# Shared expert in pieces of four token tiles, with two pauses among the row scatters and a sixth pair of second projections ahead of the slots

## The chip, the cores and the metric

The kernel runs on one core of a Trainium2 chip. The metric is the time of one execution on the device, in microseconds (us). The engines are TensorE (PE), VectorE (DVE), ScalarE (ACT), GpSimd (POOL) and SyncE (SP, which only issues DMAs here).

## What is computed

32 sequences of 64 tokens with 256 features (2048 tokens) go through a cross attention without projections and a feed-forward layer with 8 routed experts (top 2) and a shared one. All is float32.

```python
x = x + _L0_xattn_ref(_layernorm(x, axis=-1), ctx_2048, ctx_2048)
x = x + _L0_ffn_ref(_layernorm(x, axis=-1), gate_w, gate_bias, shared_gw, shared_dw, up_w, down_w)
...
yg = xf @ shared_gw.T                       # 256 -> 2 * 352
y, g = jnp.split(yg, 2, axis=-1)
shared = jax.nn.silu(g) * y @ shared_dw.T   # 352 -> 256
...
for e in range(N_EXPERTS):                  # up_w[e]: 256 -> 2 * 176, down_w[e]: 176 -> 256
    out = out + h @ down_w[e].T * we[:, None]
```

## The kernel before

The 2048 tokens are 16 tiles (NT) of 128. Every engine's program is written out by hand, and the engines meet through semaphores; each engine carries its instructions out in the order in which they are written. There are three stages.

**Attention, steps p = -3 to 15.** Step p handles tile p. `z`, the second layernorm's result, follows it: at step p TensorE transposes tile p-3 and computes the gate logits of tile p-4 (`z_bank`), ScalarE copies the transposed tile to `zTh` (`from_z_bank`), and VectorE computes its low part `zTl` (`z_low`, line 724). So this work still runs in steps 16 to 19. Every product of float32 values that needs its accuracy is made of three matmuls, high by high, high by low and low by high (`three`, lines 975 to 977). Routing is done in batches of four tiles: VectorE's `route_scores`, `route_pick`, TensorE's `ranks` between, VectorE's `rows`; the last batch's run at steps 19, 20, 21 and 21, and `slot_counts`, `slot_starts` and `slot_table` at 22, 23 and 24.

**Shared expert, steps 16 to 32.** The shared expert's first projection gives 2 x 352 features, in three chunks (128, 128, 96 rows) of each half. A piece n is one chunk (n % 3) of one group (n // 3) of GT = 2 tiles, 256 tokens: TensorE makes both halves in one bank of PSUM (`shared_up`, 12 matmuls of 256 columns), ScalarE takes a tanh of the gate half into `s_sg` (`Silu` from piece 17 on), VectorE makes the product `s_hm` in two operations (lines 821, 822; one with `Silu`, line 825). Piece n uses bank n % 3, so it waits for the product of piece n-3. `shared_down(t)` is the second projection of one tile (three float32 products of 256 columns, six matmul instructions in the profile), and `shared_add` adds it to `x_all`. At step p the engines handle piece p-16: TensorE ahead of `z_bank(p)`, ScalarE at the end of its step, VectorE one step later, behind its `z_low`. 17 pieces and the second projections of tiles 0 to 9 come ahead of the slots; piece 17 comes into slot 0, piece 18 into slot step 40. Meanwhile POOL scatters rows of `z_all` to `slot_rows` in HBM, sorted by expert: 32 indirect DMAs, 8 in the steps and 24 behind them (`SEND_LATER`, line 523). SyncE waits until all 32 have landed (line 378) and then loads the rows of the slots, three ahead.

**Slots, s = 0 to 41, and the end.** 39 slots (128 rows of one expert each) go through transposes (line 1128), first projection (line 1145), transposes (1154) and second projection (1166 to 1171); POOL scatters each result to `expert_out`. When the last has landed, SyncE loads them back, sorted by token (`y_all`, five loads, line 392). On TensorE pieces 19 to 23 follow and the second projections of tiles 10 to 15, which are "folded": an identity matmul adds `x_all` (line 1071), and another one the weighed second expert result (`add_weighed`, line 1079), so that VectorE has one operation left for such a tile (line 948). The other tiles need line 948 and half of a wide add (line 956). ScalarE weighs the second result of every tile (line 655). Sixteen stores end the kernel.

Of the kernel before, what the change touches and what calls it, by code (L numbers as in the profile page):

```python
# [5 lines left out]
def xattn_moe_kernel(nc, x, ctx_kv, ctx_kvT, up_wT, down_wT, shared_upT, shared_dnT, gate_wT, gate_bias, out):  # L6
# [6 lines left out]
    S = 64  # L13
# [17 lines left out]
    GT = 2  # L31
# [11 lines left out]
    with ExitStack() as stack:  # L43
# [90 lines left out]
        s_sg = sb("s_sg", [P, 2, GN])  # L134
# [11 lines left out]
        leap = q[0:1, :, :].rearrange("p j d -> p (j d)")[:, 0:SLOTS * E].rearrange("p (s e) -> p s e", e=E)  # L146
        fidx = z_all[:, :, D + 1:D + 1 + K]
# [12 lines left out]
        s_gu = [bank[0], bank[1], bank[2]]  # L160
        s_dn = [bank[3][:, 0:D], bank[4][:, 0:D]]
        e_xt = [bank[6][:, 0:D], bank[3][:, 0:D]]
        late_gu = [bank[3], bank[6], bank[1]]
        late_dn = [bank[i][:, 0:D] for i in (0, 4, 2, 5, 7, 3)]
# [85 lines left out]
        PIECES = range(NG * SC + SC)  # L250


        PAUSE = SC * (NG - 2)
        EARLY, LATE = range(PAUSE), range(PAUSE, len(PIECES))

        STEPS = range(STEPS.start, NT + PAUSE - 1)

        def after(p):  # L260
            return p - NT if p >= NT else None


        DOWNS = {n: [] for n in PIECES}
        for t in range(NT):
            n = SC * (t // GT) + t % GT + SC + 1
            DOWNS[n - 1 if n == PAUSE - 1 else n].append(t)


        def gu(n):  # L270
            return bank[7] if n == PAUSE - 1 else (s_gu if n in EARLY else late_gu)[n % 3]

        EARLY_DOWNS = sum(len(DOWNS[n]) for n in EARLY)
        assert not DOWNS[PAUSE - 1]

        def dn(t):
            return late_dn[t - FOLDED[0]] if t in FOLDED else s_dn[t % 2]
# [5 lines left out]
        FOLDED = [t for n in LATE for t in DOWNS[n]]  # L283
        assert FOLDED == list(range(FOLDED[0], NT)) and FOLDED[0] % 2 == 0

        WEIGH_TO = [0, 0, 0, 2, 4, NT, NT, NT, NT]
        TAIL_TO = [0, 0, 0, 2, 4, 6, 8, 10, 10]
        assert len(TAIL_TO) == len(WEIGH_TO) == len(LATE)  # L290

        def tails_after(n, to=TAIL_TO):
            i = n - PAUSE
            return range(to[i - 1] if i else 0, to[i])
# [14 lines left out]
        def down_split(p):  # L309
            e = p - NT - NL - GT  # L310
            return e if 0 <= e < LAST else None
# [88 lines left out]
        def _(pool):  # L400
# [122 lines left out]
            for t, k in SEND_LATER:  # L523
                scatter(t, k)
# [9 lines left out]
        def _(act):  # L534
# [3 lines left out]
            def shared_piece(n):  # L538
                if n < NG * SC:
                    m = CHUNK[n % SC]  # L540
                    act.wait_ge(sup_done, n + 1)
                    if n >= 2:
                        act.wait_ge(shm_done, n - 1)
                    if n < PAUSE - 1:

                        nc.scalar.activation(s_sg[0:m, n % 2, :], gu(n)[0:m, 0:GN], ACT.Tanh,  # L546
                                             scale=0.5).then_inc(ssg_done, 1)
                    else:
                        nc.scalar.activation(s_sg[0:m, n % 2, :], gu(n)[0:m, 0:GN], ACT.Silu).then_inc(ssg_done, 1)
# [51 lines left out]
            for p in STEPS:  # L601
                if live(p):
                    exponentials(p, 0)
                    exponentials(p, 1)

                if up_split(p) is not None:
                    expert_high(up_split(p), False)
                if live(p + 2) or live(p - 2):
                    normalised(p - 1)
                from_z_bank(p)  # L610
                if 1 <= p < DC + 1:
                    act.wait_ge(sw_in, 16)
                    copy(suh[:, p - 1, :], su_raw[:, p - 1, :]).then_inc(sw_high, 1)
                if down_split(p) is not None:
                    expert_high(down_split(p), True)
                if after(p) is not None:
                    shared_piece(after(p))

            for s in ESTEPS:
# [7 lines left out]
                if s == 0:  # L627
                    shared_piece(PAUSE - 1)
# [28 lines left out]
            for n in LATE[1:]:  # L657
                shared_piece(n)
                for t in tails_after(n, WEIGH_TO):
                    weigh_second(t)  # L660

        @block.vector
        def _(dve):
# [148 lines left out]
            def shared_piece(n):  # L812
                if n < NG * SC:
                    m = CHUNK[n % SC]
                    dve.wait_ge(ssg_done, n + 1)
                    h = s_hm[0:m, n // SC % 2, n % SC, :]
                    if n % SC == 0 and n // SC >= 2:
                        dve.wait_ge(sdn_done, GT * (n // SC - 1))
                    g, u = gu(n)[0:m, 0:GN], gu(n)[0:m, GN:2 * GN]
                    if n < PAUSE - 1:  # L820
                        link(nc.vector.scalar_tensor_tensor(s_sg[0:m, n % 2, :], s_sg[0:m, n % 2, :], 1.0, u, ALU.add, ALU.mult))
                        nc.vector.scalar_tensor_tensor(h, s_sg[0:m, n % 2, :], 0.5, g,  # L822
                                                       ALU.mult, ALU.mult).then_inc(shm_done, 1)
                    else:
                        nc.vector.tensor_tensor(h, s_sg[0:m, n % 2, :], u, ALU.mult).then_inc(shm_done, 1)

                for t in (DOWNS.get(n - 1, []) if n != PAUSE - 1 else []) + (DOWNS[n] if n == PAUSE - 2 else []):
                    if t not in FOLDED:
                        shared_add(t)

            def shared_add(t):
                dve.wait_ge(sdn_done, t + 1)
                nc.vector.tensor_tensor(x_all[:, t, :], dn(t), x_all[:, t, :], ALU.add).then_inc(sacc_done, 1)  # L833
# [38 lines left out]
            for p in STEPS:  # L872
# [14 lines left out]
                if after(p):  # L887
                    shared_piece(after(p) - 1)
# [12 lines left out]
            shared_piece(PAUSE - 2)  # L901

            for s in ESTEPS:
# [11 lines left out]
                if s == 0:  # L915
                    shared_piece(PAUSE - 1)
# [47 lines left out]
            for n in LATE:  # L964
                shared_piece(n)
                tails(tails_after(n))
            tails(range(tails_after(LATE[-1]).stop, NT))
        @block.tensor
        def _(pe):
# [68 lines left out]
            def shared_up(g, c):  # L1038
                n, m = SC * g + c, CHUNK[c]
                if n == 0:  # L1040
                    pe.wait_ge(sw_low, DC)

                    pe.wait_ge(exp_done, B2 * NT)
                if n == PAUSE - 1:

                    pe.wait_ge(dest_done, len(BATCHES))
                    pe.wait_ge(count_done, 1)
                elif n >= 3:
                    pe.wait_ge(shm_done, n - 2)
                if c == 0:  # L1050
                    pe.wait_ge(zl_done, GT * (g + 1))
                t = slice(g * GN, (g + 1) * GN)
                for h in range(2):
                    f = slice(h * HS + c * P, h * HS + c * P + m)
                    last = three(gu(n)[0:m, h * GN:(h + 1) * GN],
                                 [(suh[:, d, f], sul[:, d, f], zTh[:, d, t], zTl[:, d, t]) for d in range(DC)])
                last.then_inc(sup_done, 1)

            def shared_down(t):
# [4 lines left out]
                if t in FOLDED:  # L1064

                    pe.wait_ge(ey_done, SLOTS if t >= FOLDED[4] else SLOTS - 1)
                elif t >= 2:
                    pe.wait_ge(sacc_done, t - 1)
# [12 lines left out]
            def shared_piece(n):  # L1081
                piece_up(n)
                piece_downs(n)

            def piece_up(n):
                if n < NG * SC:
                    shared_up(n // SC, n % SC)

            def piece_downs(n):
                for t in DOWNS[n]:  # L1090
                    shared_down(t)
# [7 lines left out]
            for p in STEPS:  # L1099
# [4 lines left out]
                if after(p) is not None:  # L1104
                    shared_piece(after(p))
# [15 lines left out]
            for s in ESTEPS:  # L1121
                if slot(s):
                    if s < 2:

                        pe.wait_ge(*((el_done, NT) if s == 0 else (sacc_done, EARLY_DOWNS)))
# [5 lines left out]
                if s == 0:  # L1131
                    shared_piece(PAUSE - 1)
                if slot(s - 1):
                    t, j = s - 1, (s - 1) % 2
                    if t < 2:

                        pe.wait_ge(shm_done, PAUSE - 1 if t else PAUSE - 2)
# [9 lines left out]
                if slot(s - 2):  # L1147
                    t = s - 2
                    pe.wait_ge(ehm_done, t + 1)
                    if t == 0:  # L1150
                        pe.wait_ge(hm_pad, 1)
                        pe.wait_ge(x1_done, NT)
# [4 lines left out]
                if slot(s - 3):  # L1157
# [3 lines left out]
                    if t == 0:  # L1161
                        pe.wait_ge(dn_low, LAST)
                        pe.wait_ge(shm_done, PAUSE)
# [8 lines left out]
                if s == SLOTS + 1:  # L1172
                    piece_up(LATE[0])

            piece_downs(LATE[0])
            for n in LATE[1:]:
                shared_piece(n)
# [46 lines left out]
```

## Time and profile before

| | us |
|---|---|
| runs before, median of 3 | 226.77 |
| lowest and highest | 224.56, 228.19 |
| the profiled execution | 224.95 |
| its span from first to last instruction | 223.2 |
| TensorE busy | 208.0 (93%) |
| VectorE busy | 163.5 (73%) |
| ScalarE busy | 130.7 (59%) |
| POOL busy | 115.1 (52%) |

The profile is of one execution. Times in its rows are counted from the start of the span. Matmuls are pipelined, so the distance between the starts of two matmuls tells what one costs, and the length of one is longer. The name at the right of "<-" in a row is what an instruction reads, the one at its left what it writes; "bank" is any of the eight banks of PSUM, "cr" holds the rows of the slots in the second stage.

### The profile page before, as it was taken

Reading aid. Unit: us, or ns where it says so; the run is one execution under the profiler, and the core shown is the slowest. Engines: PE = TensorE matmul, PEld = TensorE weight load, DVE = VectorE, ACT = ScalarE, POOL = GpSimd, SP = SyncE. Lnnn points to the kernel's source line nnn. Section 1 sums busy time; section 2 is a strip of 40 time slices with the busy share of each in tenths; the row PEclk is TensorE's granted clock in tenths of the full one; section 3 lists DMA queues with packets and bytes.
Section 4 is the critical chain, followed back from the end, with each engine's and each line's share of the span. In section 5 each row is a group of like instructions: output and inputs, shape, how many; then the busy total and the mean of one; then the engine's idle time right before and its main releaser. Section 6 shows DMA issues by size and latency. Waiting matters only on the chain.

```text
span 223.2 us, 5508 instructions
## 1 busy us (share of the span) xinstructions
PE 208.0 (93%) x1509; PEld 182.7 (82%) x1509; DVE 163.5 (73%) x615; ACT 130.7 (59%) x408; POOL 115.1 (52%) x163
## 2 busy tenths in 40 slices
PE   6995999799898999989999998999999999899993
PEld 6763676476576999979989888999999998889982
DVE  2577878999988687997456698777777677531684
ACT  3588999988674423331255765566666566441480
POOL 4458888587687677777101443454445534350000
PEclk9999999999999999999999999999999999999999
DMA  5889977699121132232223343444444534124997
GB/s 163 282 288 363 301 258 212 168 305 279 45 75 52 52 125 102 100 109 94 78 73 98 104 123 122 122 148 130 146 145 122 148 121 146 52 72 141 427 342 244
DMA packets 25597, 36.13 MB, mean 162 GB/s; under 512 B 5248, under 2 KB 20352, under 8 KB 25184
## 3 DMA queue, kind: packets, MB, share of 16 engines
q1 hardware_dynamic: 22160, 26.22, 38.1%
q0 software_dynamic: 3408, 9.57, 11.8%
q8 instruction: 13, 0.21, 0.4%
q14 instruction: 16, 0.13, 0.2%
HBM read 22.02 MB, written 13.75 MB: 160 GB/s over the span
## 4 chain that ended last, share of the span: by engine, by line
PE 56%; DVE 19%; ACT 13%; issue 6%; DMA 3%; POOL 2%; SPq 0%; DVEq 0%; ACTq 0%; POOLq 0%
PE bank L975 10%; PE bank L977 9%; PE bank L976 9%; PE bank L1073 8%; ACT att L570 7%; DVE nb L705 3%; PE bank L1128 3%; PE bank L1154 3%; PE bank L1166 2%; PE bank L1171 2%; DMA cr<-slot_rows 2%; PE bank L1170 2%; PE bank L1167 2%; PE bank L1168 2%; ACT q L583 1%
## 5 line engine op out<-in xcount | busy, mean ns | idle before, releaser
L529 POOL DMA_INDIRECT expert_out<-att,yi x39 | 37.5, 962 | 57.0 <-ACT att L536 57.0
L465 POOL DMA_INDIRECT slot_rows<-z_all,desti x32 | 32.9, 1027 | 9.3 <-issue 9.3
L975 PE MATMUL bank<-uph,xh 128*128 x78 | 28.7, 368 | 2.0 <-issue 1.1
L570 ACT ACTIVATE att<-bank,nb 128x256 f32<-128x256 f32 x64 | 29.5, 486 | 1.2 <-DVE nb L705 1.2
L975 PE MATMUL bank<-zTh,suh 128*128 128x256 f32 (+1 forms) x96 | 29.5, 307 | 0.0
L977 PE MATMUL bank<-zTh,sul 128*128 128x256 f32 (+1 forms) x96 | 27.0, 281 | 0.0
L976 PE MATMUL bank<-zTl,suh 128*128 128x256 f32 (+1 forms) x96 | 26.9, 281 | 0.0
L634 ACT ACTIVATE att<-bank 128x176 f32<-128x176 f32 x39 | 12.4, 318 | 23.8 <-PE bank L977 23.8
L976 PE MATMUL bank<-upl,xh 128*128 x78 | 25.2, 323 | 0.0
L977 PE MATMUL bank<-uph,xl 128*128 x78 | 25.1, 322 | 0.0
L1073 PE MATMUL bank<-sd,s_hm 128*128 128x256 f32 (+1 forms) x96 | 23.3, 380 | 0.9 <-DVE x_all L833 0.9
L705 DVE TENSOR_REDUCE nb<-bank 128x2 f32<-128x512 f32 x32 | 20.5, 684 | 2.6 <-PE bank L990 2.6
L1001 PE MATMUL bank<-att,vT 128*64 128x256 f32 x128 | 17.5, 392 | 5.1 <-POOL vT L490 5.0
L908 DVE TENSOR_TENSOR xl<-bank,xh 128x256 fp32r<-128x256 f32 x39 | 16.5, 424 | 7.7 <-ACT xh L536 7.6
L922 DVE TENSOR_TENSOR q<-att,bank 128x176 f32<-128x176 f32 x39 | 13.1, 337 | 12.3 <-ACT att L634 12.3
L1073 PEld LDWEIGHTS bank<-sd,s_hm 128*128 128x128 f32 (+1 forms) x96 | 17.6, 190 | 3.2 <-DVE s_hm L822 1.1
L536 ACT ACTIVATE att<-bank 128x256 f32<-128x256 f32 x39 | 15.0, 385 | 8.7 <-PE bank L1171 8.7
L478 POOL TENSOR_TENSOR rstd<-ve,mhalf 128x2 f32<-128x2 f32 (+1 forms) x20 | 12.9, 645 | 12.7 <-DVE ve L696 12.7
L546 ACT ACTIVATE s_sg<-bank 128x256 f32<-128x256 f32 (+1 forms) x17 | 6.5, 383 | 21.8 <-PE bank L977 18.3
L990 PE MATMUL bank<-q,cr 64*128 64x256 f32 x128 | 18.2, 403 | 0.5 <-ACT q L583 0.3
L975 PEld LDWEIGHTS bank<-uph,xh 128*128 128x128 f32 x78 | 14.7, 188 | 4.2 <-issue 3.9
L1095 PE MATMUL bank<-ident 128*128 128x128 f32 x100 | 16.5, 309 | 1.7 <-POOL ident L410 1.7
(141 smaller groups left out, 596.9 us busy)
## 6 DMA issues: line engine op xcount, KB each, us to landing
cr<-slot_rows SPq DMA_DIRECT2D x39, 136.0 KB, 2.1
y_all<-expert_out SPq DMA_DIRECT2D x3, 1024.0 KB, 9.1
upl_raw<-up_wT SPq DMA_DIRECT2D x8, 352.0 KB, 3.5
cr<-ctx_kv SPq DMA_DIRECT2D x16, 128.0 KB, 3.8
crT<-ctx_kvT SPq DMA_DIRECT2D x16, 128.0 KB, 3.0
dnl_raw<-down_wT SPq DMA_DIRECT2D x8, 256.0 KB, 4.6
out<-x_all SPq DMA_DIRECT2D x16, 128.0 KB, 2.3
x_all<-x SPq DMA_DIRECT2D x1, 1024.0 KB, 7.9
```

Of the source, the lines that this page charges most:

```text
L465: nc.gpsimd.indirect_dma_start(slot_rows, bass.IndirectOffsetOnAxis(ap=desti[:, k, t:t + 1], axis=0), z_all[:, t, :], None).then_inc(sent, 16)
L529: nc.gpsimd.indirect_dma_start(expert_out, bass.IndirectOffsetOnAxis(ap=yi[:, t:t + 1], axis=0), ys[t % 3], None).then_inc(y_out[t % 3], 16)
L570: last = nc.scalar.activation(att[:, j, m:m + D], ps_s[j][b][:, c * D:(c + 1) * D], ACT.Exp, bias=nb[:, j, n:n + 1], accum_out=rs[:, j, n: ...
L705: nc.vector.tensor_reduce(m[:, b, :], ps_s[j][b][:, :].rearrange("p (c d) -> p c d", c=DC), AX.X, ALU.max, negate=True).then_inc(nb_done, 1)
L908: nc.vector.tensor_tensor(xl[:, s % 2, :], e_xt[s % 2], xh[:, s % 2, :].bitcast(F32), ALU.subtract).then_inc(exl_done, 1)
L975: mm(o, ah, bh, start=(n == 0), stop=False)
L976: mm(o, ah, bl, start=False, stop=False)
L977: last = mm(o, al, bh, start=False, stop=(n == len(parts) - 1))
L990: last = mm(ps_s[j][b][:, c * D:(c + 1) * D], cr[r, k % NL, e], q[r, j, :], start=True, stop=True)
L1001: last = mm(ps_o[j][b * S:(b + 1) * S, :], vT[:, j, c, b, :], att[:, j, m:m + D], start=(c == 0), stop=(c == DC - 1))
L1073: last = mm(dn(t), s_hm[0:m, g % 2, c, s], sd[0:m, c, :], start=(c == 0 and t not in FOLDED), stop=(c == SC - 1 and t not in FOLDED))
L1095: mm(warm[j], ident[:], ident[:], start=(i == 0), stop=False, skip_group_check=True)
```

## The change

Groups of the shared expert have four tiles (GT = 4), so there are 12 pieces of 512 tokens instead of 24 of 256; a piece fills two banks, one for each half, and a matmul writes 512 columns. Ahead of the slots two pairs of banks are used in turn, so that piece n waits for the product of piece n-2. `s_sg` is laid over `crT`. The order of pieces and pairs of second projections ahead of the slots is written out (`AFTER`): nine pieces (the same work as 18 before) and six pairs (12 tiles, before 10). `Silu` begins with piece 8, the last ahead of the slots, and no piece is in slot 0. Adds take a pair at a time. Piece 9 is in slot step 40, pieces 10 and 11 come behind the slots, then the four folded tiles 12 to 15. All weighing and adding up comes behind piece 11 on VectorE and ScalarE. POOL waits for the first pair of second projections (`sdn_done` 2) before the ninth of its later scatters, and for the eighth piece (`sup_done` 8) before the seventeenth.

```diff
-    GT = 2
+    GT = 4
...
-        s_sg = sb("s_sg", [P, 2, GN])
...
+        s_sg = crT[:, :, :, :, :].rearrange("p n c b s -> p (n c b s)").rearrange("p (j t) -> p j t", j=2)
...
-        s_gu = [bank[0], bank[1], bank[2]]
-        s_dn = [bank[3][:, 0:D], bank[4][:, 0:D]]
+        s_gu = [(bank[0], bank[1]), (bank[2], bank[3])]
+        s_dn = [bank[4], bank[5]]
...
+        other_gu = {8: (bank[7], bank[2]), 9: (bank[3], bank[6]), 10: (bank[0], bank[1]), 11: (bank[4], bank[2])}
+        late_dn = [bank[i][:, 0:D] for i in (3, 6, 0, 1)]
...
+        AFTER = [("up", 0), ("up", 1), ("up", 2), ("up", 3), ("down", 0), ("up", 4), ("down", 1), ("up", 5), ("up", 6),
+                 ("up", 7), ("down", 2), ("up", 8), ("down", 3), ("down", 4), ("down", 5)]
+        PAIRS = 6
+        EARLY, LATE = range(9), range(9, NG * SC)
+        SILU = EARLY[-1]
+        STEPS = range(STEPS.start, NT + len(AFTER))
...
+        FOLDED = list(range(2 * PAIRS, NT))
...
+        WEIGH_TO = [0, 0, NT]
...
-            for t, k in SEND_LATER:
+            for i, (t, k) in enumerate(SEND_LATER):
+
+                if i == 8:
+                    pool.wait_ge(sdn_done, 2)
+                if i == 16:
+                    pool.wait_ge(sup_done, 8)
                 scatter(t, k)
...
+            def shared_add(j):
+
+                dve.wait_ge(sdn_done, 2 * j + 2)
+                x = x_all[:, 2 * j:2 * j + 2, :].rearrange("p t d -> p (t d)")
+                nc.vector.tensor_tensor(x, s_dn[j % 2][:, :], x, ALU.add).then_inc(sacc_done, 2)
...
-                if after(p):
-                    shared_piece(after(p) - 1)
+                kind, n = after(p - 1)
+                if kind == "up":
+                    shared_piece(n)
+                if kind == "down":
+                    shared_add(n)
                 routing(p)
...
-                if s == 0:
-                    shared_piece(PAUSE - 1)
...
             for n in LATE:
                 shared_piece(n)
-                tails(tails_after(n))
-            tails(range(tails_after(LATE[-1]).stop, NT))
+            tails(range(NT))
...
-                if n == PAUSE - 1:
+                if n == EARLY[-1]:
 
                     pe.wait_ge(dest_done, len(BATCHES))
                     pe.wait_ge(count_done, 1)
-                elif n >= 3:
-                    pe.wait_ge(shm_done, n - 2)
+                    pe.wait_ge(shm_done, n)
+                elif n == LATE[-1]:
+
+                    pe.wait_ge(ey_done, SLOTS - 1)
+                elif n >= 2:
+                    pe.wait_ge(shm_done, n - 1)
...
-                    last = three(gu(n)[0:m, h * GN:(h + 1) * GN],
+                    last = three(gu(n)[h][0:m, :],
...
+            def pair(j):
+                shared_down(2 * j)
+                shared_down(2 * j + 1)
...
-                if after(p) is not None:
-                    shared_piece(after(p))
+                kind, n = after(p)
+                if kind == "up":
+                    shared_up(n // SC, n % SC)
+                if kind == "down":
+                    pair(n)
                 z_bank(p)
...
-            piece_downs(LATE[0])
             for n in LATE[1:]:
-                shared_piece(n)
+                shared_up(n // SC, n % SC)
+            for t in FOLDED:
+                shared_down(t)
```

## Rows read from the trace of the kernel before

**Rows 1.** The page's 40 slices: TensorE's granted clock, in tenths.

```profile
PEclk9999999999999999999999999999999999999999
```

**Rows 2.** Busy time by stretches (start:end, length, each engine's busy us, clock, DMA).

```profile
71.00:113.20 42.20, 41.27 (x312) 39.26 (x311) 32.32 (x119) 12.33 (x33) 27.03 (x30) 1.00 0.27 95
113.20:199.60 86.40, 84.04 (x611) 80.33 (x610) 61.93 (x247) 52.31 (x160) 36.54 (x38) 1.00 0.39 117
199.60:223.20 23.60, 20.21 (x122) 18.21 (x120) 12.47 (x27) 8.78 (x22) 0.96 (x1) 1.00 0.78 279
```

**Rows 3.** Chain that ended last: start us, length us, what.

```profile
201.58 1.30 PE bank L1073 x6
...
217.69 2.64 DVE x_all L948 x6
```

**Rows 4.** TensorE's timeline (start us, length us, what), end of the shared stretch.

```profile
109.19 0.28 PE L975 MATMUL bank<-zTh,suh 128*128 128x256 f32 x1
...
110.49 0.29 PE L977 MATMUL bank<-zTh,sul 128*128 128x256 f32 x1
110.62 2.76 PE L1073 MATMUL bank<-sd,s_hm 128*128 128x256 f32 x12
113.22 0.38 PE L1128 MATMUL bank<-ident,cr 128*128 128x128 f32 x2
```

**Rows 5.** TensorE's timeline, first expert slot.

```profile
114.98 0.41 PE L975 MATMUL bank<-uph,xh 128*128 x1
115.23 0.32 PE L976 MATMUL bank<-upl,xh 128*128 x1
...
115.71 0.32 PE L976 MATMUL bank<-upl,xh 128*128 x1
```

**Rows 6.** TensorE's timeline, step 17 behind its piece.

```profile
74.77 0.17 PE L975 MATMUL bank<-gwh,zTh 128*128 128x8 f32 x1
...
75.35 0.44 PE L1021 MATMUL bank<-ident,z_all 128*128 128x128 f32 x2
...
75.84 0.34 PE L975 MATMUL bank<-zTh,suh 128*96 128x256 f32 x1
```

**Rows 7.** ScalarE's timeline: copy of tile 14, table load, weighing at the end.

```profile
75.90 0.38 ACT L536 ACTIVATE zTh<-bank 128x256 fp32r<-128x256 f32 x1
...
114.04 1.28 ACT L549 ACT_TABLE_LOAD   x1
...
216.46 1.70 ACT L655 ACTIVATE y_all<-y_all,wk 128x256 f32<-128x256 f32 x4 [0.83 <-DMA y_all<-expert_out]
```

**Rows 8.** VectorE's timeline: step 17, one wide operation, slot 0.

```profile
76.31 0.42 DVE L724 TENSOR_TENSOR zTl<-bank,zTh 128x256 fp32r<-128x256 f32 x1 [1.30 <-ACT zTh L536]
76.66 0.41 DVE L821 SCALAR_TENSOR_TENSOR s_sg<-s_sg,bank 128x256 f32<-128x256 f32 x1
77.10 0.42 DVE L822 SCALAR_TENSOR_TENSOR s_hm<-s_sg,bank 128x256 f32<-128x256 f32 x1
...
90.51 0.68 DVE L837 TENSOR_TENSOR dnl<-dnl_raw,dnh 128x512 fp32r<-128x512 f32 x1
...
114.05 0.43 DVE L908 TENSOR_TENSOR xl<-bank,xh 128x256 fp32r<-128x256 f32 x1 [0.21 <-ACT xh L536]
```

**Rows 9.** POOL's timeline: first and last of 24 later scatters.

```profile
75.33 1.04 POOL L465 DMA_INDIRECT slot_rows<-z_all,desti  x1 [0.50 <-issue]
...
105.89 0.96 POOL L465 DMA_INDIRECT slot_rows<-z_all,desti  x1 [0.30 <-issue]
```

**Rows 10.** SyncE's queue: issues of slot rows (39) and expert results (5).

```profile
109.38 78.59 SPq L386 DMA_DIRECT2D cr<-slot_rows  x39
203.25 2.36 SPq L392 DMA_DIRECT2D y_all<-expert_out  x5
```

**Rows 11.** The page's DMA issues: size of one, us to landing (median).

```profile
cr<-slot_rows SPq DMA_DIRECT2D x39, 136.0 KB, 2.1
```

**Rows 12.** Line 392, loads of expert results: time from issue to landing.

```profile
DMA to landing us min/median/max: 3.6/6.5/11.4
```

More of the change, by code:

```diff
@@ L309, in down_split @@
         def down_split(p):
-            e = p - NT - NL - GT
+            e = p - NT - NL - 2
             return e if 0 <= e < LAST else None
@@ L658, in _ @@
                 shared_piece(n)
-                for t in tails_after(n, WEIGH_TO):
+                for t in weighed_after(n):
                     weigh_second(t)
@@ L812, in shared_piece @@
             def shared_piece(n):
[L813 to L833, printed above, removed]
+                m = CHUNK[n % SC]
+                dve.wait_ge(ssg_done, n + 1)
+                h = s_hm[0:m, n // SC % 2, n % SC, :]
+                if n % SC == 0 and n // SC >= 2:
+                    dve.wait_ge(sdn_done, GT * (n // SC - 1))
+                g, u = [b[0:m, :] for b in gu(n)]
+                if n < SILU:
+                    link(nc.vector.scalar_tensor_tensor(s_sg[0:m, n % 2, :], s_sg[0:m, n % 2, :], 1.0, u, ALU.add, ALU.mult))
+                    nc.vector.scalar_tensor_tensor(h, s_sg[0:m, n % 2, :], 0.5, g,
+                                                   ALU.mult, ALU.mult).then_inc(shm_done, 1)
+                else:
+                    nc.vector.tensor_tensor(h, s_sg[0:m, n % 2, :], u, ALU.mult).then_inc(shm_done, 1)
+            def shared_add(j):
+                dve.wait_ge(sdn_done, 2 * j + 2)
+                x = x_all[:, 2 * j:2 * j + 2, :].rearrange("p t d -> p (t d)")
+                nc.vector.tensor_tensor(x, s_dn[j % 2][:, :], x, ALU.add).then_inc(sacc_done, 2)
             def down_low(e):
@@ L900, in _ @@
                     nc.vector.memset(hm[:, :, H:D], 0.0).then_inc(hm_pad, 1)
-            shared_piece(PAUSE - 2)
+            shared_add(AFTER[-1][1])
             for s in ESTEPS:
@@ L1063, in shared_down @@
                     pe.wait_ge(sd_in, 16)
[L1064 to L1068, printed above, removed]
+                if t not in FOLDED and t >= 4:
+                    pe.wait_ge(sacc_done, t // 2 * 2 - 2)
                 s = slice(i * P, (i + 1) * P)
@@ L1103, in _ @@
                     pe.wait_ge(const_done, 9)
-                if after(p) is not None:
-                    shared_piece(after(p))
+                kind, n = after(p)
+                if kind == "up":
+                    shared_up(n // SC, n % SC)
+                if kind == "down":
+                    pair(n)
                 z_bank(p)
@@ L1150, in _ @@
                     if t == 0:
+                        pe.wait_ge(sacc_done, 2 * PAIRS)
                         pe.wait_ge(hm_pad, 1)
```

70 lines of the change are left out of this document (20 added, 50 removed).

## The prediction

> **What bounds the kernel now.** I read the chain of work that ended last first, then the busy time by stretches, then TensorE's timeline in the two stretches that the change touches, and last the timelines of the engines that feed it.
>
> The change touches three stretches. From 71 to 113.2 us TensorE is busy for 41.27 of 42.20 us, from 113.2 to 199.6 (the expert slots) for 84.04 of 86.40, and behind them for 20.21 of 23.60; VectorE is far from full in all three [rows 2]. The chain runs through TensorE's second projections from 201.58 on and only then through six VectorE operations, 2.64 us together [rows 3]. So before the slots and inside them TensorE is the bound: what is put ahead of the slots delays all 39 of them one to one. The granted clock is full in every slice [rows 1], which is the 2.4 GHz level.
>
> Two things lie just under this bound. POOL's last row scatter starts at 105.89 and the first load of slot rows is issued at 109.38 [rows 9, 10], so 3.49 us lie between them; such a load lands after 2.1 us [rows 11], at 111.5. TensorE asks for it at 113.22 [rows 4]: the sends have 1.7 us to spare. At the end, five loads of the expert results are issued from 203.25 [rows 10]; the last, issued at about 205.0 (their 2.36 us less one issue), took 11.4 us [rows 12], so it landed at 216.4, and ScalarE could weigh the last four tiles only from 216.46 [rows 7].
>
> **Wider pieces.** In a first projection 11 matmul steps of 256 columns take 110.49 - 109.19 = 1.30 us, 0.118 each, 1.43 for the piece of twelve [rows 4]. An expert's matmul has 352 columns and takes (115.71 - 115.23)/3 = 0.16 [rows 5]. That is 0.042 us for 96 columns, 0.43 ns a column, and a fixed part of about 0.01. A 512-column matmul comes to 0.225 us, a piece to 2.70, against 2 x 1.43 = 2.86. Nine pieces ahead of the slots save 1.4 us and the three behind 0.5. Bounds: not under the 256-column 0.118, not over twice it, 0.236.
>
> The Trainium skill, "TensorE: Matmul & The Clock Gate", section "Back-to-back issue gap", gives about 131 ns for 512 columns in a stream of load and matmul pairs. By it a piece would be 1.6 us and the nine would save 11.6 instead of 1.4. The trace's step from 256 to 352 columns speaks against it; it is kept as a rival.
>
> **Sixth pair ahead.** A pair of second projections is 2.60 us [rows 4]. It moves in front of the slots: +2.6. Behind them it saves more, since its two tiles need no identity matmuls there, but that is only worth what the end can take (below).
>
> **Two banks in turn instead of three.** This is the largest term. Before, piece n waits for the product of piece n-3; now each wide piece fills a pair of banks and waits for that of n-2. In steps 17 and 18 TensorE still has attention tail work between pieces, and VectorE's order puts the low part of z (line 724) ahead of the piece's product. So piece 2 now waits for this: transposes of tile 14, ScalarE's copy, VectorE's low part, the two operations of piece 0. In the trace of before the transposes start at 75.35 [rows 6], the copy at 75.90 [rows 7], the low part at 76.31, the first operation at 76.66 [rows 8]: 1.31 us from transposes to product. The two operations are now 512 wide. A 512-wide VectorE operation takes 0.68 us [rows 8], so with the 0.04 to start the second, 1.40 us, and 0.1 for the semaphore. The chain is 1.31 + 1.40 + 0.1 = 2.8 us. Against it TensorE has 0.49 us of work left, from 75.35 to 75.84 (transposes and rank matmuls) [rows 6]. It waits 2.3 us. Before, this wait did not exist. The same holds for piece 3, which waits for piece 1 behind the low part of tile 15, without rank matmuls to cover (0.25 us): 2.5 us. Sum 4.8. Bounds: nothing if VectorE got piece 0 in earlier, which its written order excludes; 6 if semaphores cost more. The later pieces have a pair or another piece between them (2.6 or 2.7 us of cover against about 2.4 for activation and product); VectorE has routing and the slot table in there too, so I take one more wait of 0.5 ahead of piece 8, and drop the 1.1 us or so that TensorE waits in the stretch now (42.20 - 41.27 = 0.93 [rows 2]).
>
> When TensorE is ready for the slots: start 71.0 (the stretch of [rows 2]); nine pieces 24.3, six pairs 15.6, gate logits, transposes and ranks about 3.6 (74.77 to 75.84 is the longest of four, 1.07 [rows 6]); waits 5.3. This gives 119.8, against 113.22.
>
> **The pauses.** After eight later scatters POOL waits for the first pair, after sixteen for eight pieces. Behind the waits stand all later scatters, behind these SP's load of slot rows. By the walk: piece 1 ends at 77.3, 78.4 with logits and ranks; piece 2 starts at 80.7, piece 3 at 86.9, the pair ends at 92.8, piece 7 at 106.4. POOL's 24 later scatters take (105.89 - 75.33)/23 = 1.33 us each [rows 9], so eight are out by about 86 and the first pause costs 7 us, the second 3. Eight scatters are left at 106.7: the last starts at 116.0, SP issues at 116.0 + 3.49 = 119.5, rows land at 121.6. That is 1.8 us after TensorE is ready. A cost of the pauses themselves: 1.8, between 0 and 3.
>
> **Start of the slots.** Before, a piece of 96 rows filled TensorE while slot 0's rows were split, and the first expert matmul was at 114.98 [rows 5]. Now nothing fills it: from transposes (113.22) to the end of the low part (114.05 + 0.43) are 1.26 us [rows 4, 8], so 1.35. The table load of 1.28 us [rows 7] moves ahead and is hidden under the pairs; it was under that piece, so it gives little. First expert matmul at 121.6 + 1.35 = 123.0: **8.0 later**.
>
> **Behind the slots.** The piece put into the last slots is wide: 2.70 - 1.42 = +1.3, ahead of the last expert product, so the loads of y are issued at 203.25 + 8.0 + 1.3 = 212.5. TensorE has 4.9 us less work there (three pieces save 0.5, two tiles less 2 x 2.2). But the last y lands 13.2 us after the first issue: 225.7. Then four activations (1.70 for four [rows 7]), an identity matmul and VectorE's 0.44 (2.64 / 6 [rows 3]): VectorE ends 2.8 later, at 228.5. From its end at 220.33 (217.69 + 2.64) to the span's end are 2.87 us, so 231.4. Of the 4.9 only 1.1 is kept. VectorE alone, with twelve tiles of 0.79 (0.44 and half of a 0.69 wide add, an estimate from the 0.68 of [rows 8]) and four of 0.44 from the first landing at 216.1, gives 227.4, earlier.
>
> **Sum**: +8.0 +1.3 -1.1 = +8.2 us, on a profiled execution of 224.95 (span 223.2 and 1.75 around it): 233.2. The median of the runs lies 1.8 above that execution, by which it would be 235.0. I say 234.0.
>
> **Rivals.**
> 1. *The waits are there and the pauses hidden* (scatters closer than 1.33, or pieces later than I think): TensorE sets the start at 119.8, the first expert matmul comes at 121.2, total +6.4, 231.4. Same side; taken with the forecast.
> 2. *No wait at pieces 2 and 3.* For it: TensorE waits only 0.93 us in this stretch now [rows 2]. Against: the order of lines 724 and 821 in the trace, 76.31 and 76.66 [rows 8]. Then piece 7 ends 4.8 earlier and the sends with it: +3.4, 228.4 (230.2 by the median), within 2%. It decides where the two waits together are under 1.1 us: with 3.7 us less the total is at +4.5, the 2% line.
> 3. *Wide matmuls are much cheaper*, down to the lower bound of 0.118. Pieces 0 to 7 then gain up to 9 us on TensorE, but VectorE's own work (routing, table, products) holds piece 7 to some 100.5. Slots start 2.1 late, nothing is added behind them, and the end keeps 1.1: +1.0, 226.0, no change. The rule that stands beside this case is the one of "TensorE: Matmul & The Clock Gate" named above, in the Trainium skill.
> 4. *The end gives more.* TensorE's tail shrinks by 4.9 us, and if y landed in time all of it would count: +8.2 - 3.8 = +4.4, 229.4. The landing at 216.4 speaks against it [rows 7, 12].
> 5. *Worse*: the gaps of over 2 us on TensorE bring a lower granted clock, or VectorE's table work delays pieces 5 to 7 by more, 2 to 4 us further: 236 to 239. No such gap lies in the stretch now, so the trace can't exclude it; the full clock in all slices [rows 1] doesn't show it either.
>
> **How the numbers follow.** Forecast with rival 1: 0.62, its own range 230.5 to 237.5. Rival 2: 0.15, rival 3: 0.07, rival 4: 0.08, rival 5: 0.08. About 2% is what a measurement of this kernel tells from no change, here 222.2 to 231.3. Slower: nearly all of forecast and rival 5, 0.70. Same: rivals 2 to 4 for the most part, 0.25. Faster: 0.05, since even with every wait gone the y loads hold the end. The range, 228 to 238.5, leaves out rival 3 and the outer parts of 2 and 5.
>
> **What would show it.** TensorE idle for about 2.3 us before piece 2 and 2.5 before piece 3, released by the product at (old) line 822; 512-wide matmuls 0.225 us apart; POOL idle for 7 and 3 us; the last of the row scatters near 116, the first slot load near 119.5, first expert matmul near 123; y issued near 212.5; TensorE idle behind the slots while y lands; end at 231.4. I am wrong if piece 2 follows the ranks at once, or if the first expert matmul comes before 119.

## The result and the profile after

The changed kernel takes 240.18 us (median of 10 runs, 239.66 to 245.83) beside 224.93 us for the kernel before on the same chip: a ratio of 1.0676, 95% interval 1.064 to 1.0712. It is 6.8% or about 15 us slower, where 4% (234.0, at most 238.5) was forecast. One of the ten, 245.83, fell in a slower state of the chip (mean granted clock 0.937 against 0.950 to 0.964) and is not in the ratio. The profiled execution took 242.02 us with a span of 240.3, 17.1 us more than before (223.2).

The page's slices of the kernel after, to be read against [rows 1]:

```profile
PE   7879999898989678999995999899999999999755
...
PEclk9997999999988977999996799999999999999997
```

The granted clock is no longer full everywhere. Busy time of the kernel after by stretches (start:end, length, busy us of TensorE, its weight loads, VectorE, ScalarE and POOL with the number of instructions, granted clock, DMA share, GB/s), to be read against [rows 2]; the first, the second and the third stretch lie in the end of attention and in the shared stretch, the fifth in the first slots, the last at the end:

```profile
70.20:73.60 3.40, 3.40 (x14) 1.96 (x13) 3.12 (x23) 0.44 (x3) 2.83 (x5) 0.50 0.19 62
83.90:87.20 3.30, 3.30 (x10) 2.10 (x9) 0.00 (x0) 0.00 (x0) 1.61 (x2) 0.50 0.31 117
90.70:94.00 3.30, 3.26 (x8) 2.59 (x9) 1.26 (x2) 0.00 (x0) 0.00 (x0) 0.50 0.00 0
94.20:120.00 25.80, 25.80 (x126) 20.94 (x125) 19.64 (x59) 8.55 (x15) 13.34 (x14) 1.00 0.18 68
128.30:135.00 6.70, 5.50 (x21) 4.96 (x21) 2.21 (x9) 1.81 (x6) 0.00 (x0) 0.50 0.26 75
135.10:216.00 80.90, 79.37 (x571) 75.94 (x570) 59.30 (x236) 48.67 (x152) 36.47 (x38) 1.00 0.40 121
234.10:237.40 3.30, 3.30 (x8) 2.31 (x8) 1.69 (x4) 0.99 (x3) 0.00 (x0) 0.50 1.03 355
```

So in these five stretches TensorE ran at 1.2 GHz for 20 us, and once more in attention (from 19.0, 3.4 us). Behind the third of them, from 94.2 to 120, it was busy for all of 25.80 us, so the later pieces up to there did not wait. TensorE's timeline of the kernel after (start us, length us, what; in brackets the idle time before it and what ended it) has what it waited for ahead of pieces 2 and 3, in slot 0 and at the end:

```profile
82.98 0.48 PE L965 MATMUL bank<-zTh,suh 128*96 128x512 f32 x1 [2.12 <-DVE s_hm L814]
...
90.74 0.79 PE L965 MATMUL bank<-zTh,suh 128*128 128x512 f32 x1 [2.32 <-DVE s_hm L814]
...
127.93 0.41 PE L1115 MATMUL bank<-ident,cr 128*128 128x128 f32 x2 [2.23 <-DMA cr<-slot_rows]
129.22 0.66 PE L1115 MATMUL bank<-ident,cr 128*128 128x128 f32 x2 [0.87 <-DMA cr<-slot_rows]
130.20 0.66 PE L965 MATMUL bank<-uph,xh 128*128 x1 [0.32 <-issue]
...
233.95 3.68 PE L1071 MATMUL bank<-y_all,ident 128*128 128x256 f32 x8 [2.75 <-ACT y_all L647]
```

Each of these four waits of over 2 us is followed within a microsecond by a stretch at half the clock; the stretch at 70.2 has no such wait ahead of it. POOL's timeline of the kernel after, the two pauses (13.04 and 4.16 us of idle time, against 7 and 3 in the forecast) and the last scatter (against [rows 9]), and SyncE's queue (against [rows 10]):

```profile
98.85 0.96 POOL L454 DMA_INDIRECT slot_rows<-z_all,desti  x1 [13.04 <-PE bank L1065]
...
112.82 1.45 POOL L454 DMA_INDIRECT slot_rows<-z_all,desti  x1 [4.16 <-PE bank L967]
...
122.25 0.96 POOL L454 DMA_INDIRECT slot_rows<-z_all,desti  x1 [0.30 <-issue]
```

```profile
125.74 79.22 SPq L375 DMA_DIRECT2D cr<-slot_rows  x39
220.24 2.45 SPq L381 DMA_DIRECT2D y_all<-expert_out  x5
```

### The profile page after: what moved, and what is told of

Its sections match the earlier page's. It is cut to its first block, busy times and chain, and to the rows that moved or that the text cites. A ratio compares the mean times of both kernels' runs of the same rounds, so it can differ in the third digit from the quotient of the medians.

```text
span 240.3 us, 5152 instructions
## 1 busy us (share of the span) xinstructions
PE 216.0 (90%) x1357; PEld 179.2 (75%) x1357; DVE 162.6 (68%) x591; ACT 129.6 (54%) x396; POOL 114.0 (47%) x163
## 4 chain that ended last, share of the span: by engine, by line
issue 27%; PE 19%; POOL 19%; DVE 12%; DMA 11%; ACT 7%; SPq 4%; POOLq 0%; DVEq 0%; ACTq 0%
POOL expert_out L523 15%; DMA y_all<-expert_out 5%; ACT att L563 5%; PE bank L965 4%; PE bank L966 4%; PE bank L967 4%; DVE nb L697 3%; POOL slot_rows L454 3%; DMA sul_raw<-shared_upT 3%; PE bank L1065 2%; PE bank L1071 2%; PE bank L991 1%; DVE zTl L716 1%; DMA slot_rows<-z_all,desti 1%; DMA expert_out<-att,yi 1%
## 5 line engine op out<-in xcount | busy, mean ns | idle before, releaser
L454 POOL DMA_INDIRECT slot_rows<-z_all,desti x32 | 32.0, 1001 | 25.9 <-PE bank L1065 13.0
L965 PE MATMUL bank<-zTh,suh 128*128 128x512 f32 (+1 forms) x48 | 21.4, 446 | 4.4 <-DVE s_hm L814 4.4
L1065 PE MATMUL bank<-sd,s_hm 128*128 128x256 f32 (+1 forms) x96 | 22.2, 380 | 0.0
L991 PE MATMUL bank<-att,vT 128*64 128x256 f32 x128 | 18.8, 416 | 3.5 <-POOL vT L479 3.4
L980 PE MATMUL bank<-q,cr 64*128 64x256 f32 x128 | 19.1, 419 | 1.7 <-issue 0.9
L530 ACT ACTIVATE xh<-bank 128x256 fp32r<-128x256 f32 x39 | 14.8, 381 | 10.6 <-PE bank L1115 10.5
L966 PE MATMUL bank<-zTl,suh 128*128 128x512 f32 (+1 forms) x48 | 20.3, 422 | 0.0
L967 PE MATMUL bank<-zTh,sul 128*128 128x512 f32 (+1 forms) x48 | 19.9, 415 | 0.0
L1115 PE MATMUL bank<-ident,cr 128*128 128x128 f32 x78 | 15.6, 283 | 3.1 <-DMA cr<-slot_rows 3.1
L980 PEld LDWEIGHTS bank<-q,cr 64*128 64x128 f32 x128 | 11.6, 194 | 8.8 <-issue 6.7
```

The source lines that it names most:

```text
L454: nc.gpsimd.indirect_dma_start(slot_rows, bass.IndirectOffsetOnAxis(ap=desti[:, k, t:t + 1], axis=0), z_all[:, t, :], None).then_inc(sent, 16)
L530: return nc.scalar.activation(o, i, ACT.Copy)
L965: mm(o, ah, bh, start=(n == 0), stop=False)
L966: mm(o, ah, bl, start=False, stop=False)
L967: last = mm(o, al, bh, start=False, stop=(n == len(parts) - 1))
L980: last = mm(ps_s[j][b][:, c * D:(c + 1) * D], cr[r, k % NL, e], q[r, j, :], start=True, stop=True)
```

## The experiments

Each ratio is to the kernel before, run beside it; the range behind it is its 95% interval, and an uncertainty of a difference is worked out from two such intervals. One per cent is 2.25 us. Line numbers are of the kernel that a row belongs to. The diffs are excerpts; `...` marks what is left out.

**e1: identity matmuls where TensorE waits.**

```diff
             def shared_up(g, c):
                 n, m = SC * g + c, CHUNK[c]
+                if n in FILLS:
+                    pe.wait_ge(x1_done, NT)
+                    keep_warm(FILLS[n], n % 2)
...
+            FILLS = {2: 7, 3: 8}
...
+            SLOT_FILL = 8
...
+                    if s == 0:
+                        pe.wait_ge(shm_done, 8)
+                        for i in range(SLOT_FILL):
+                            mm(bank[0][:, 0:P], ident[:], ident[:], start=(i == 0), stop=False, skip_group_check=True)
...
             for t in FOLDED:
                 shared_down(t)
+            keep_warm(10, 1)
```

> The changed kernel with identity matmuls of 128 columns (results not used) put on TensorE where it waits: 7 ahead of piece 2, 8 ahead of piece 3, 8 ahead of slot 0's transposes, 10 ahead of the weighed adds at the end. The waits themselves stay. Theory A, waits cost their own length and on top the lower granted clock that follows them: the mean clock goes from 0.95 to 0.99 or 1.00, pieces 2 and 3 start at about the same distance behind the ranks as now, and the time falls by 7 to 9 us (each window at 1.2 GHz lasts 3.4 us and costs half, and there are five of them behind the start of the shared stretch), to 231 to 233. Theory B, the clock falls for another reason (wide matmuls, the transfers): the clock stays at 0.95 to 0.96 and the time within 1 us.

Measured: 235.71 us, ratio 1.0464 (1.0368 to 1.0559). The profiled execution, with a span of 233.5 against 240.3, had the full clock; in the other two that the ratio rests on it was 0.993 and 0.999. TensorE's timeline of e1 (each filler matmul shows as two instructions):

```profile
79.25 1.81 PE L1082 MATMUL bank<-ident 128*128 128x128 f32 x14
81.52 0.47 PE L965 MATMUL bank<-zTh,suh 128*96 128x512 f32 x1 [0.46 <-DVE s_hm L814]
...
85.24 1.95 PE L1082 MATMUL bank<-ident 128*128 128x128 f32 x16
87.72 0.50 PE L965 MATMUL bank<-zTh,suh 128*128 128x512 f32 x1 [0.53 <-DVE s_hm L814]
```

The filler does nothing for the result and TensorE waits as long for the product, 1.81 + 0.46 and 1.95 + 0.53 us. Still the kernel is 4.8 us faster by the ratios, with an uncertainty of 2.3, and 6.8 by the two profiled executions, of which 1.5 lie ahead of piece 2 (81.52 against 82.98), where the two kernels have the same code. So theory A holds: the waits cost their length, and the lower clock comes on top. Theory B, that wide matmuls or transfers lower the clock, falls: both are still there. The gain is less than the 7 to 9 us expected.

**e2: a third pair of banks.**

```diff
-        s_gu = [(bank[0], bank[1]), (bank[2], bank[3])]
+        s_gu = [(bank[0], bank[1]), (bank[2], bank[3]), (bank[4], bank[5])]
...
-            return other_gu[n] if n in other_gu else s_gu[n % 2]
+            return other_gu[n] if n in other_gu else s_gu[n if n < 3 else (n - 3) % 2]
...
-                elif n >= 2:
+                elif n == 2:
+                    pe.wait_ge(x1_done, NT)
+                elif n in (3, 4):
+                    pe.wait_ge(shm_done, n - 2)
+                elif n >= 5:
                     pe.wait_ge(shm_done, n - 1)
...
-                        pe.wait_ge(shm_done, 7)
+                        pe.wait_ge(shm_done, 8)
```

> The changed kernel with a third pair of banks: piece 2 goes to banks 4 and 5 (free until the first second projections), pieces 3 to 7 to banks 0, 1 and 2, 3 in turn, so that pieces 3 and 4 wait for the product of piece n-3, as in the kernel before. Pauses and all else stay. Theory A: both waits (2.1 and 2.3 us) go and with them the two lower-clock windows at 83.8 and 90.7 us (1.7 each); piece 7 ends about 8 us earlier, and the scatters and slots, which hang on it, move with it: about 232. Theory C, the pauses set the time and not TensorE: the pauses hang on the same pieces, so the same here; what tells it apart is e3. If the waits only move to later pieces: a gain under 3 us.

Measured: 232.52 us, ratio 1.0344 (1.0279 to 1.0409). Both waits are gone and 7.5 us with them (1.0676 less 1.0344, of 225; uncertainty 1.7), as theory A had it. TensorE came to the end of its pairs at 117.4, 8.3 us earlier than in the kernel after, and the slots moved from 127.9 to 119.6. The wait for slot rows stayed, and so did the lower clock in the first slots.

**e3: no pauses**, in the changed kernel.

```diff
-                if i == 8:
-                    pool.wait_ge(sdn_done, 2)
-                if i == 16:
-                    pool.wait_ge(sup_done, 8)
```

> The changed kernel without POOL's two pauses. Theory A: the scatters end near 107, but TensorE is ready for the slots only at about 125.5, so slot 0's transposes come at 125.7 instead of 127.9, and the idle time there shrinks from 3.4 us to 1.3, which may spare the lower-clock windows at 128 to 135: a gain of 2 to 5 us, 235 to 238. Theory C, the pauses cost most of the loss: the first slot load is issued 16 us later than before because of them, so a gain of 10 us or more, under 231.

Measured: 235.55 us, ratio 1.047 (1.0384 to 1.0555), 4.6 us faster than with them (uncertainty 2.1). The first slot load is issued at 113.9 instead of 125.7, but slot 0 starts at 123.7: TensorE is late by itself. The pauses are not the bulk of the loss.

**e4: e2 and e3 together.**

> e2's third pair of banks and e3's missing pauses together: all that is left of the change is the wide pieces, the sixth pair, the new order and the late tails. Theory A: TensorE comes to slot 0 at about 115 to 116, the clock stays full, the span ends about 1.5 to 3 us behind that of the kernel before: 226 to 229. If the rest of the change is itself costly (the late tails, for one): 231 or more.

Measured: 228.5 us, ratio 1.0174 (1.0106 to 1.0242). The two edits give 5.0% together, 3.3% and 2.1% alone: within the intervals they add up. Busy time of e1, e3 and e4 in the shared stretch, in this order, one line of each kernel, with the clock behind POOL's busy time:

```profile
71.00:120.00 49.00, 48.01 (x260) 39.54 (x257) 31.08 (x100) 12.45 (x26) 26.87 (x30) 1.00 0.20 75
```

```profile
71.00:120.00 49.00, 44.57 (x213) 35.77 (x210) 29.89 (x97) 12.46 (x26) 26.48 (x30) 0.93 0.23 83
```

```profile
71.00:120.00 49.00, 47.87 (x243) 38.77 (x240) 31.96 (x103) 13.12 (x28) 26.30 (x29) 0.98 0.23 83
```

e3 keeps the waits ahead of pieces 2 and 3 (2.11 and 2.31 us) and with them a clock of 0.93 in this stretch. In e4 they are gone; its 0.98 is the rest of a stretch at 1.2 GHz that began in attention, at about 69.5.

**e5: the pauses alone, in the kernel before** (`sup_done` 16 there is the same work as 8 wide pieces).

```diff
-            for t, k in SEND_LATER:
+            for i, (t, k) in enumerate(SEND_LATER):
+                if i == 8:
+                    pool.wait_ge(sdn_done, 2)
+                if i == 16:
+                    pool.wait_ge(sup_done, 16)
                 scatter(t, k)
```

> The kernel before with POOL's two pauses alone: before the ninth later scatter it waits for two second projections, before the seventeenth for 16 pieces of 256 tokens (the same tokens and features as eight wide ones). The pieces' timing is that of before: the 16th piece ends at about 109, against a last scatter at 105.9 without pauses. Theory A: eight scatters then follow, the last starts near 118.5, the first slot load is issued near 122 (109.4 before), rows land near 124, while TensorE is ready at 113.2. A loss of 11 us plus one or two lower-clock windows: 236 to 241. So the pauses cost what the piece they hang on and eight scatters need behind TensorE's readiness: much here, 2 us in the changed kernel as it came late anyway. If POOL's waiting is hidden: within 2 us of before.

Measured: 237.58 us, ratio 1.0532 (1.0476 to 1.0587). POOL's timeline and SyncE's queue of e5, then its busy time by stretches:

```profile
86.46 0.96 POOL L465 DMA_INDIRECT slot_rows<-z_all,desti  x1 [0.98 <-PE bank L1077]
...
110.02 0.95 POOL L465 DMA_INDIRECT slot_rows<-z_all,desti  x1 [13.75 <-PE bank L981]
```

```profile
122.33 5.06 SPq L386 DMA_DIRECT2D cr<-slot_rows  x4
```

```profile
110.00:117.00 7.00, 3.77 (x22) 3.10 (x21) 2.86 (x7) 0.54 (x2) 5.46 (x6) 0.97 0.27 100
117.00:131.00 14.00, 6.42 (x29) 6.38 (x30) 2.14 (x8) 3.13 (x6) 2.19 (x3) 0.53 0.24 70
```

TensorE was idle for 10.8 us ahead of slot 0; the granted clock fell within that time, and it then ran at the lower level up to about 130. The loss is 12 us, as expected (11 and the lower clock). What a pause costs depends on who is late without it: 12 us here, where TensorE is ready at 113.8, 4.6 in the changed kernel, where it is ready only at 125.7.

**e6: five pairs ahead of the slots**, on e4.

```diff
-                 ("up", 7), ("down", 2), ("up", 8), ("down", 3), ("down", 4), ("down", 5)]
-        PAIRS = 6
+                 ("up", 7), ("down", 2), ("up", 8), ("down", 3), ("down", 4)]
+        PAIRS = 5
...
-        late_dn = [bank[i][:, 0:D] for i in (3, 6, 0, 1)]
+        late_dn = [bank[i][:, 0:D] for i in (5, 7, 3, 6, 0, 1)]
...
+                if t in FOLDED[1:2]:
+                    pe.wait_ge(ey_done, SLOTS)
```

> e4 (third pair of banks, no pauses) with five pairs of second projections ahead of the slots instead of six, and six folded tiles at the end. My term for the sixth pair: 2.6 us of TensorE ahead of the slots, nothing kept at the end, since the end hangs on the landing of the expert results. So 2.0 to 3.0 us faster than e4, and even with the kernel before within 1 us. Rival: the end pays for the two tiles (2 x 2.2 us more TensorE work there), no gain over e4.

Measured: 225.81 us, ratio 1.0009 (0.9977 to 1.0042), about 3.7 us faster than e4 with an uncertainty of some 1.7. That holds the 2.6 us of the pair and leaves no price at the end. With this the whole loss is undone: 7.5 us for the banks, 4.6 for the pauses and 3.7 for the pair are 15.8, against a loss of 15.2. What is left of the change, the wide pieces, their order and the late adds, comes out about even.

**e7 and e8: cover in slot 0; piece 9 behind the slots.** e7 (the first diff) is e4 with the sixth pair between slot 0's transposes and its first matmul and with e1's filler at the end; e8 also moves piece 9 (the second diff, on TensorE; ScalarE's part follows it).

```diff
-                 ("up", 7), ("down", 2), ("up", 8), ("down", 3), ("down", 4), ("down", 5)]
+                 ("up", 7), ("down", 2), ("up", 8), ("down", 3), ("down", 4)]
...
                     last.then_inc(ext_done, 1)
+                if s == 0:
+                    pair(5)
...
+            keep_warm(10, 1)
```

```diff
-                if s == SLOTS + 1:
-                    shared_up(LATE[0] // SC, 0)
-
-            for n in LATE[1:]:
+            for n in LATE:
```

> e4 with the sixth pair moved between the transposes and the first expert matmul of slot 0, where TensorE waits about 0.8 us for the low part (the kernel before had a piece there), and ten identity matmuls ahead of the weighed adds at the end, where TensorE waits 2.9 us and the granted clock falls. Expected: 0.8 to 1.3 us from the first, up to 1 us from the second: 1 to 2 us faster than e4, about 226.5 to 227.5 beside a before of 225.

> e7 with piece 9 behind the second projection of the last slot instead of in front of it. The load of the expert results, on which the end hangs, waits for that slot; a wide piece in front of it costs 2.7 us less the wait that it fills (about 0.9). Expected: the loads are issued 1.5 to 2 us earlier and the end comes as much earlier: 1.5 us faster than e7. If TensorE's own work sets the end: no gain.

Measured: e7 227.77 us, ratio 1.0068 (1.0028 to 1.0109); e8 225.9 us, 1.0038 (1.0002 to 1.0073). e7 gains 1.1% on e4 (2.4 us, uncertainty 1.8, where 1 to 2 were expected). e8 gains 0.3% on e7 by the ratios, less than the 1.5 us expected and inside the intervals. The profiled executions show more, loads of expert results issued at 202.6 instead of 206.8, but that of e7 was one of its longest (228.28, where its shortest took 225.68), and from its first expert matmul to these loads it took 4.3 us longer than e8 (90.1 against 85.8), of which the piece is 2.7. In e7 the chain ends with the last landing of expert results, in e8 with TensorE's own work (start us, length us, what):

```profile
214.78 1.30 PE bank L1065 x6
216.08 2.23 PE bank L1079 x20
218.31 0.45 PE bank L1071 x2
218.79 1.77 DVE x_all L935 x4
```

Line 1079 is the filler: once the results come earlier it stands on the path with 2.23 us. That takes back a part of the gain; how much is not shown for e8 itself.

**e9 and e12: what the runs point to, with and without the filler.** Both have the third pair of banks, no pauses, five pairs with the fifth in slot 0, and piece 9 behind the slots. e9 has the filler at the end too. There it goes into bank 5, in which the sum of tile 10 is still open, and the output of e9 lacks a part of that sum; the output of e12, the same kernel without the filler, has it. Only the time of e9 is used here.

> The pieces that the runs so far point to, together: wide pieces, third pair of banks, no pauses, five pairs ahead of the expert matmuls with the fifth of them between slot 0's transposes and its first matmul, piece 9 behind the last slot's second projection, ten identity matmuls ahead of the weighed adds. From e6 (even with before): 0.8 us less at slot 0, 1.5 to 2 us less at the end. Expected 223 to 224 beside a before of 225.4, a ratio of 0.99. If the end is set by TensorE with six folded tiles: no gain over e6.

> e9 without the ten identity matmuls ahead of the weighed adds. In e9 they stood on the path: with six folded tiles TensorE is busy to the end, and they added 2.2 us (217.13 to 219.36) ahead of the last adds. Expected 2 us faster than e9: a ratio of 0.995 to 0.998 to the kernel before, a gain of 0.5 to 1 us. If the landing of the expert results sets the end instead: even with e9.

Measured: e9 225.94 us, ratio 1.0062 (1.0042 to 1.0083); e12 223.24 us, ratio 0.991 (0.988 to 0.9941). The end of e9's chain and of e12's:

```profile
217.13 2.23 PE bank L1080 x20
219.37 0.45 PE bank L1072 x2
219.84 2.64 DVE x_all L934 x6
```

```profile
215.00 1.29 PE bank L1066 x6
216.29 0.45 PE bank L1072 x2
216.77 2.64 DVE x_all L934 x6
```

e9 missed: no gain over e6, since the filler stands on the path. Without it the same kernel is 0.9% faster than the kernel before, by 0.6 to 1.2%. That is 1.5% or 3.4 us less than e9, more than the 2 us expected; the filler's 2.23 us account for the larger part, and the rest stays open.

**e10: two banks in turn, alone, in the kernel before.**

```diff
-        s_gu = [bank[0], bank[1], bank[2]]
+        s_gu = [bank[0], bank[1]]
...
+                elif 2 <= n < PAUSE:
+                    pe.wait_ge(shm_done, n - 1)
                 elif n >= 3:
                     pe.wait_ge(shm_done, n - 2)
...
```

> The kernel before with its narrow pieces, but two banks in turn instead of three ahead of the slots: piece n waits for the product of piece n-2. Nothing else changes. My theory of the waits: the chain from the transposes over the low part to the product is as long as in the changed kernel less the wider operations (2.2 instead of 2.8 us), so piece 2 waits about 1.6 us and piece 3 about 1.8, and later pieces that follow one another directly wait a few tenths each: 3.5 to 6 us of waits, plus one or two lower-clock windows of 1.7: 229 to 233. Rival: with narrow pieces VectorE keeps up and the third bank was never needed: within 1 us of before.

Measured: 235.53 us, ratio 1.0501 (1.0472 to 1.053). TensorE's timeline of e10, the rows with a wait for the product:

```profile
78.96 0.36 PE L975 MATMUL bank<-zTh,suh 128*96 128x256 f32 x1 [1.58 <-DVE s_hm L822]
83.25 0.39 PE L975 MATMUL bank<-zTh,suh 128*128 128x256 f32 x1 [1.78 <-DVE s_hm L822]
...
96.14 0.39 PE L975 MATMUL bank<-zTh,suh 128*128 128x256 f32 x1 [0.26 <-DVE s_hm L822]
...
104.68 0.39 PE L975 MATMUL bank<-zTh,suh 128*128 128x256 f32 x1 [1.42 <-DVE s_hm L822]
```

The waits at pieces 2 and 3 are the 1.6 and 1.8 us expected, but the whole came out at 11 us instead of 4 to 9. The profiled execution, whose span is 8.5 us longer than that of before, has 5.0 us of these waits and a mean clock of 0.976, which is 5.6 us lost over the span. Of these 3.4 lie from 83.9 to 90.7 (6.8 us at 1.2 GHz), behind the first two waits, and 1.7 in attention, which the edit doesn't touch. So the waits and the clock behind them are the price; up to 1.7 us of it, an estimate from this one execution, are attention's.

**e11: e1 without pauses** (and without the filler ahead of slot 0).

> e1 (identity matmuls where TensorE waits ahead of pieces 2 and 3 and at the end) without the pauses and without the eight identity matmuls ahead of slot 0. It gives the price of the pauses at full clock: in e1 TensorE is done with the sixth pair at 120.8 and slot 0's transposes start at 123.9. Expected 2.5 to 3.5 us faster than e1, about 232.5 to 233. If something else delays slot 0 there: no change.

Measured: 233.84 us, ratio 1.0391 (1.0346 to 1.0437), 1.6 us faster than e1 with an uncertainty of about 2.4, where 2.5 to 3.5 were expected. The pauses' own price at full clock is not settled better than that.

## Why the prediction was wrong

The forecast gave the way, the waits for the two banks and the wait for the slot rows, and half the size: +8.2 us on the profiled span, where +17.1 came. The step that failed is the granted clock, for which its sum has no term. Of the 8.9 us that are missing, e1 takes away 6.8 (1.5 of them ahead of piece 2) and leaves 2.1. The walk of times of the forecast, beside the changed kernel and e1, the same kernel at full clock (us from the span's start, from their timelines):

| | forecast | after | e1 |
|---|---|---|---|
| piece 2 starts | 80.7 | 83.0 | 81.5 |
| piece 3 starts | 86.9 | 90.7 | 87.7 |
| first pair | 90.2 | 95.7 | 91.2 |
| last scatter starts | 116.0 | 122.3 | 117.7 |
| first slot load issued | 119.5 | 125.7 | 121.8 |
| first expert matmul | 123.0 | 130.2 | 126.2 |
| loads of expert results | 212.5 | 220.2 | 213.5 |
| end of the span | 231.4 | 240.3 | 233.5 |

- **Two banks in turn** was right: waits of 2.12 and 2.32 us against 2.3 and 2.5, ended by the product (line 814, old line 822). e2 takes them away and e10 makes them in the kernel before. The 0.1 us that the chain has for the semaphore stands in no row; here it was 0.05, from the product's end (82.24 + 0.69) to 82.98.
- **The clock** is the step that failed. The sum prices every wait by its length alone, as if TensorE kept 2.4 GHz behind it. The lower clock stood in rival 5 with a chance of 0.08 and 2 to 4 us, though the prediction had just worked out two gaps of over 2 us and said itself that the full clock of [rows 1] couldn't exclude it, as the kernel before has no such wait in this stretch. In pieces 2 and 3, in the first slots and in the last adds TensorE ran at 1.2 GHz; a wide matmul took 0.43 us there (84.94 to 85.37) and 0.23 otherwise. e1 puts 4.8 us on it by the ratios, with an uncertainty of 2.3; the end of rival 5's own range, 239, was passed too.
- **Wide pieces**: 0.23 us a matmul against 0.225. So rival 3 falls. The figure of the Trainium skill, "TensorE: Matmul & The Clock Gate", "Back-to-back issue gap", about 131 ns for 512 columns, is not borne out: each wide matmul at full clock took 0.23 us, and no run here shows 0.131 us from start to start.
- **The pauses** were put too low: forecast 1.8 us behind TensorE's readiness. It was 2.2 to the first transposes, but slot 1's rows came late too (0.87), and the clock fell. From the first slot load to the first expert matmul were 4.5 us (4.4 in e1) and not 3.5. e3 gives 4.6 us for the pauses instead, with the clock in it.
- **The sixth pair**: 2.6 in the forecast, 3.7 plus or minus 1.7 in e6, with nothing won at the end. Right within that.
- **The end**: 1.1 us of the 4.9 were to be kept. From the first load of results to the span's end are 20.1 us, against 20.0 before: nothing was kept. Here the four last adds ran at 1.2 GHz (3.68 us, 1.99 in e1). In e1, at full clock, it is 20.0 as well: there the last results landed 14.0 us after the first issue and not 13.2 as in the kernel before.
- Rival 1 falls, as the pauses weren't hidden; rival 2, as there were waits; and rival 4, as the end gave nothing. The other half of rival 5, table work of VectorE ahead of pieces 5 to 7, didn't come: TensorE had no idle time from 94.2 to 120.

## What to carry to other kernels

A bank less in a ring shows not in the mean busy time but where the consumer's order puts other work ahead of the release: write down the chain from the producer's last step to the release and compare it with the work that lies between. Price each new wait of TensorE twice, by its length and by the clock that may fall behind it: here about 1.7 us for each stretch of 3.3 or 3.4 us at half the clock, with one or two such stretches behind all but one of the waits of over 2 us in the changed kernel and e4. And where a queue is made to wait for a piece of another engine, count what is still left in the queue behind it and what the rest of that engine takes.

## What the runs showed of the hardware that I had not expected

- Waits of 2.1 to 2.8 us on TensorE were followed by stretches at 1.2 GHz (83.9 to 87.2, 90.7 to 94.0, 128.3 to 135.0, 234.1 to 237.4 in the changed kernel). In e10 two waits of 1.58 and 1.78 us, 4.3 us from start to start of what they held up, were followed by one, too (83.9 to 90.7). Single waits of 0.8 to 1.4 us in the shared stretch and the slots were not. It isn't a rule without exception: in e4 a wait of 2.88 us near the end (218.1) was not followed by one before the last adds.
- In the profiles of e1, e3, e5, e6, e7 and e8 attention ran at the full clock, as before; in those of the changed kernel, e2, e4, e9, e10, e11 and e12, whose attention has the same code, it fell once or twice for a short while (at 19.0 and 70.2 in the changed kernel), and the shared stretch began at 72.7 in the changed kernel, against 71.0 before and 71.6 in e1. That part belongs to no edit here, and what decides it stays open.
- Fifteen matmuls on an identity matrix whose result nobody reads, put into two waits of 4.4 us together, made the kernel faster (e1, together with the filler in slot 0 and at the end, by 4.8 us); ten of them, put where TensorE's work sets the end, cost 2.2 us (e9).
